# Normalising the edge blocks on ScalarE instead of VectorE in a graph attention layer

**Trace summary.** How to read it: one execution, slowest core, us unless ns; L and a number is a source line. 1 busy time by engine, 2 the same in 40 slices (tenths; PEclk the granted TensorE clock), 3 DMA queues, 4 the chain that set the end, 5 groups by cost and what they waited for, 6 DMA issues and landing times.

```text
span 2092.3 us, 61648 instructions
## 1 busy us (share of the span) xinstructions
PE 2016.0 (96%) x18894; PEld 1955.7 (93%) x18894; DVE 1514.7 (72%) x4919; ACT 1206.0 (58%) x2087; POOL 1343.7 (64%) x1696
## 2 busy tenths in 40 slices
PE   6999999999999995999999999999999999999994
PEld 6999999999999995999999999999999999999984
DVE  5888888888888885566667666766766766766763
ACT  4888888888888884344444444444444444444442
POOL 2444444444444445678888878888888887888852
PEclk9999999999999997999999999999999999999997
DMA  6999999999999997555566666666666666666631
GB/s 236 375 396 398 395 395 398 393 398 396 396 399 394 397 397 252 135 154 162 169 171 184 184 175 192 193 185 194 199 188 195 203 191 192 204 198 193 206 119 43
DMA packets 172736, 535.81 MB, mean 256 GB/s; under 512 B 57851, under 2 KB 86173, under 8 KB 172692
## 3 DMA queue, kind: packets, MB, share of 16 engines
q1 hardware_dynamic: 118420, 325.42, 43.2%
q0 software_dynamic: 54272, 209.83, 31.7%
HBM read 326.57 MB, written 235.18 MB: 268 GB/s over the span
## 4 chain that ended last, share of the span: by engine, by line
PE 56%; issue 2%; POOL 1%; DVE 1%; ACT 1%; DMA 0%; POOLq 0%; DVEq 0%; ACTq 0%
PE psum L577 13%; PE psum L608 13%; PE psum L602 13%; PE psum L621 7%; PE psum L587 6%; PE psum L654 2%; PE psum L624 1%; PE psum L644 1%; POOL xs L527 0%; ACT xdT L678 0%; DMA xd<-in_x_dram,idx 0%; POOL out_dram L563 0%; PE psum L646 0%; DVE res L718 0%; POOL rstd L556 0%
## 5 line engine op out<-in xcount | busy, mean ns | idle before, releaser
L236 PE MATMUL psum<-w_node,xT 128*128 128x130 f32 x4704 | 592.6, 275 | 2.4 <-DVE res L294 2.2
L236 PEld LDWEIGHTS psum<-w_node,xT 128*128 128x128 f32 x4704 | 558.6, 191 | 2.9 <-issue 2.4
L673 ACT COPY aggT<-psum 128x768 f32<-128x768 f32 x201 | 160.7, 800 | 596.1 <-PE psum L577 587.2
L355 POOL TENSOR_SCALAR negmean<-part 128x1 f32<-128x1 f32 x392 | 203.7, 520 | 402.7 <-DVE res L294 401.5
L264 ACT ACTIVATE junk<-res,negmean 128x768 f32<-128x768 f32 x392 | 367.3, 937 | 115.7 <-POOL negmean L355 115.7
L294 DVE SCALAR_TENSOR_TENSOR res<-psum,xin 128x384 f32<-128x384 f32 x784 | 402.1, 550 | 0.0
L808 DVE TENSOR_SCALAR res<-res,negmean,rstd 128x768 f32<-128x768 f32 x201 | 128.1, 679 | 289.1 <-POOL rstd L556 289.1
L247 PE MATMUL psum<-ident,xin 128*128 128x128 f32 x2352 | 321.8, 273 | 11.0 <-DMA xin<-in_x_dram 11.0
L577 PE MATMUL psum<-same,y 128*128 128x128 f32 x2412 | 315.8, 281 | 3.1 <-DVE y L738 3.1
L608 PE MATMUL psum<-w_agg,aggT 128*128 128x128 f32 x2412 | 312.1, 279 | 0.0
L272 ACT COPY xT<-psum 128x768 f32<-128x768 f32 x392 | 305.6, 780 | 7.8 <-PE psum L247 7.8
(11 more groups left out here) (84 smaller groups left out, 2352.2 us busy)
## 6 DMA issues: line engine op xcount, KB each, us to landing
xin<-in_x_dram SPq DMA_DIRECT2D x196, 768.0 KB, 7.3
out_dram<-res SPq DMA_DIRECT2D x195, 768.0 KB, 5.1
dst_row<-in_dst_rows_dram SPq DMA_DIRECT2D x100, 128.0 KB
apart<-apart_rows SPq DMA_DIRECT2D x201, 6.0 KB
xd<-in_x_dram,idx POOLq DMA_INDIRECT x201, 4.8
out_dram<-res,out_idx POOLq DMA_INDIRECT x201, 4.1
passed_terms<-wmd SPq DMA_DIRECT2D x200, 0.2 KB
edge_terms<-source_terms,idx POOLq DMA_INDIRECT x196, 3.1
```

Of the source, the lines that this page charges most:

```text
L236: last = nc.tensor.matmul(ps[:, c // 3, c % 3, :], xT[:, t % 2, c * P:(c + 1) * P], w_node[:, c, :], start=True, stop=True)
L355: nc.gpsimd.tensor_scalar(negmean[:, s, j, :], part[:, s, j, 0:1], part[:, s, j, 1:2], -1.0 / F, ALU.add, ALU.mult).then_inc(mean_ready, 1)
```

**Starting point.**

| | us |
|---|---|
| median of 3 runs | 2094.22 |
| lowest, highest | 2093.27, 2094.64 |
| profiled execution, its own time | 2094.15 |
| span of that execution | 2092.3 |
| TensorE busy in the span | 2016.0 (96%) |
| VectorE busy | 1514.7 (72%) |
| ScalarE busy | 1206.0 (58%) |
| GpSimd busy | 1343.7 (64%) |

**Reference program.**

```python
ft = einsum('nhd,ed->nhe', hh, W_fc)
e = leaky_relu(a1[src] + a2[dst], 0.2)          # a1, a2: ft times attn_l, attn_r
ee = exp(e - segment_max(e, dst)[dst])
alpha = ee / segment_sum(ee, dst)[dst]
agg = segment_sum(alpha[:, :, None] * ft[src], dst)
r = x + relu((hh @ W_res per head) + agg)
out = (r - mean(r)) / sqrt(var(r) + 1e-5)       # over the 768 features of a node
```

**Change tried.** A normalisation is (r + negmean) * rstd on a block of 128x768. Before, VectorE does it for both blocks of a pair. After, VectorE multiplies negmean by rstd for the pair (128x2), and ScalarE makes r * rstd + that product for each block, as the last work of its step.

```diff
+            shift2 = buf("shift2", [P, R, 1])
...
                 @block.scalar
...
                         if now:
                             square(now.blks[0])
+                        if before:
+                            act.wait_ge(shift_set, before.p + 1)
+                            for e in before.blks:
+                                nc.scalar.activation(res2[:, e.s, :], res2[:, e.s, :], ACT.Identity,
+                                                     bias=shift2[:, e.s, :], scale=rstd2[:, e.s, :]).then_inc(norm_set, 1)
                     walk(act, step)
...
                 @block.vector
...
-                    def normalise(b):
+                    def shift(b):
                         dve.wait_ge(rstd_set, b.p + 1)
-                        for e in b.blks:
-                            nc.vector.tensor_scalar(res2[:, e.s, :], res2[:, e.s, :], negmean2[:, e.s, :],
-                                                    rstd2[:, e.s, :], ALU.add, ALU.mult).then_inc(norm_set, 1)
+                        nc.vector.tensor_tensor(shift2[:, b.slots, 0], negmean2[:, b.slots, 0], rstd2[:, b.slots, 0],
+                                                ALU.mult).then_inc(shift_set, 1)
...
                         if before:
-                            normalise(before)
+                            shift(before)
                     walk(dve, step)
```

More of the change, by code:

```diff
@@ L427, in gnn_program @@
             (idx_set, out_idx_set, scaled_set, score_set, ahead_set, top_set, below_set, same_set, wm_set, rden_set,
-             den_set, alpha_set, var_set, rstd_set) = sems(
+             den_set, alpha_set, var_set, rstd_set, shift_set) = sems(
                 "idx_set out_idx_set scaled_set score_set ahead_set top_set below_set same_set wm_set rden_set "
-                "den_set alpha_set var_set rstd_set")
+                "den_set alpha_set var_set rstd_set shift_set")
             class Blk:
```

**After the run.** About level: a run takes 0.27% less time than it did.

| | before | after |
|---|---|---|
| median, us (9 runs each) | 2093.47 | 2088.69 |
| lowest, highest | 2092.95, 2094.64 | 2087.28, 2089.98 |
| profiled execution, its own time | 2094.15 | 2089.98 |
| its span | 2092.3 | 2088.0 |

The ratio is 0.9973, with a 95% interval of [0.9965, 0.9982]: the changed kernel is 4.8 us faster by the medians. The profiled execution of the changed kernel was the slowest of its nine.

A forecast was written before the change was run, and what follows sets the result against it. TensorE was taken to bound the edge stage, so only its waits could be won. Saving 2 to 6 us of them, with the last store 0.4 us later, took 3.2 us off 2094.2: 2091 us, range 2084 to 2098.

The forecast's parts named there:

- the same within 0.2%: Whole kernel: its time stays within 0.2% of before; chance 0.50, against 0.33 for faster and 0.17 for slower.
- TensorE sets the pace, only its waits can be won: Edge stage: TensorE busy 435.30 of 440 us; its waits are 4.7 us there, some 13 us over the stage's 1205 us.
- The chain root, normalisations, sum, L602 is tight, and shortens by 0.8 us: Step's end: GpSimd's rstd, VectorE's normalisations and sum, then TensorE's L602; with the product alone it ends some 0.8 us earlier.
- ScalarE gets two passes of 0.93 us and delays its next copy by 0.1 us, 0.7 us short of harm: ScalarE's step end: two added passes make the aggT copy some 0.1 us late, some 0.7 us before L608 reads it.
- The sum, 2 to 6 us of waits saved, of which 3.2 net were taken: Total over the edge stage: 2 to 6 us of TensorE's waits saved; with the later last store, 3.2 us off 2094.2.
- The last store is 0.4 us late: Kernel's end: the last block's store comes an estimated 0.4 us later, by the extra hop and the longer pass.
- The way to the slower side, a late root that makes ScalarE hold back its copy: Many pairs: rstd over 0.7 us later, aggT held back, TensorE stalls 0.1 us on 98 pairs: 2104 us; slower 0.17.

The follow-up runs named there:

- the idle tensor_scalar: Changed kernel plus two VectorE tensor_scalar passes of 128x768 on a spare tile, results unread, behind the small product: 2115.51 us, ratio 1.0099.

**Why the prediction was nearly right, and which step was too small.**

The forecast was 2091 us in a range of 2084 to 2098, with "the same within 0.2%" as the likeliest of three and faster at 0.33. The time came out at 2088.69, 4.8 us below the 2093.47 of before (0.23% by the medians, 0.27% by the ratio of the runs): inside the range, but faster by more than the 0.2% line, if narrowly: the interval of the ratio runs from 0.18% to 0.35%. That it came within 2.3 us of 2091 is partly luck: more waits were saved than forecast, and two losses that the forecast did not have took some of it back.

The main cause of the measured outcome is the delay between GpSimd's reciprocal root and VectorE's sum ahead of the projection. Before, two normalisations of 1.27 us stood in it, in every pair, and a ring hung on it: root, normalisations, sum, softmax, weighted rows, GpSimd's gathers, and the next root. A pair took 12.15 us on average before, two pauses of GpSimd included (12.12 without the 2.6 us that they cost); TensorE alone needs 12.04, the commonest time of a pair in the changed kernel. The changed kernel takes 12.08. That this delay is the cause is shown from three sides: with the normalisations kept on VectorE and only done one step later the kernel took 2085.2 us, with the root issued some 2.6 us earlier, ahead of two gathers instead of behind them, 2087.0 us, both against 2094.45; and with ScalarE normalising, but idle work of VectorE put where the normalisations had been, 2107.0 and 2115.5 us (two sums, or two operations like the normalisations). Moving work to ScalarE was therefore one way to clear the path and not what paid. How the ring closes, from the weighted rows to GpSimd's gathers, was read from the traces (the gather ends 0.89 us after them) and not tried by itself.

- **TensorE sets the pace, only its waits can be won:** right as a bound, but not the whole of it. TensorE was pulled along by the ring at almost its own rate, which a busy share of 99% does not tell from setting the pace. The Trainium skill ("Perfetto Trace Analysis", section "Tensor Engine Instruction (MATMUL, LD_WEIGHTS)") says that a matmul's reported end is an estimate. Here the waits shown as idle before the projection of the node rows (L602) were 2.1 us in 1000, and the spacing of its weight loads gives 5.8 us over the 1166 us of 96 pairs.
- **The chain root, normalisations, sum, L602 is tight, and shortens by 0.8 us:** right in place. From the root's end to the sum it shortened from 1.22 to 0.62 us on average (1.23 to 0.70 in the step shown), because TensorE then bounds the sum. The forecast's own durations, 1.27 less 0.15 us, differ by 1.1 us; it gave no reason for 0.8.
- **ScalarE gets two passes of 0.93 us and delays its next copy by 0.1 us, 0.7 us short of harm:** right in effect. A pass took 1.02 us, both together 1.95; the copy ended 0.76 us ahead of its reader.
- **The sum, 2 to 6 us of waits saved, of which 3.2 net were taken:** this is the step that missed, by size. Some 8 us of waits went: 5.8 at the projection that waits for the sum (2.6 of them in two steps where GpSimd paused and the next weight loads of TensorE came over 1.2 us late), and 2.5 at the transposes of the softmax weights (L644), which the forecast did not count. 2.2 us came anew, where TensorE waits for VectorE to copy the weights: the small variance operation ahead of that copy now takes 278 ns on average, before 162. Much the same, 2.3 us, appears with the normalisations kept on VectorE a step later, so it is not ScalarE's doing. Another 2.2 us were lost ahead of the second pair in the profiled execution, where TensorE's clock rose later; whether that is the change's doing is open.
- **The last store is 0.4 us late:** the end comes 0.7 us later, counted from the last block's weight sum, and the joining blocks ahead of it are 0.7 us quicker, since VectorE's softmax there no longer stands behind two normalisations. The tail is even.
- **The way to the slower side, a late root that makes ScalarE hold back its copy:** it did not come. From 1000 to 2000 us the weight loads of the projection that reads the copy (L608, then L609) had 17.7 us of idle time before them in the kernel before and 17.9 after. When GpSimd paused for 1.03 us near 1248 us, its next gather of source rows took 1.01 us where the step before had 1.49, and TensorE went on at its rate.

The store beside the normalisations took 1.44 us in the step shown. It is 1.05 us now, but that was not the gain: with ScalarE normalising and two idle sums on VectorE behind the product, the store took 1.02 us on average, as in the changed kernel, and the kernel 2107.0 us.

**What to carry to other kernels.**

Where the busiest engine runs at 99% and another has only short, even gaps, look for a ring that both are part of. If the time from one engine's result to the next engine's use is the same to 10 ns in every step, the use never waits for the busiest engine there, and the stretch may be part of such a ring, however little idle time stands beside it. It is a hint and no proof: in the kernel before it was 1.22 us in all 80 middle pairs, though 30 of 96 pairs ran at TensorE's own rate. Then compare the time of a step with the smallest spacing that the busiest engine ever reaches, and ask where in an in-order program the work may stand whose result nobody needs soon. Moving the normalisation one step later on its own engine gave all of the gain (2085.2 us), without another engine.

**What the runs showed of the hardware.**

- In the kernel before, an indirect gather that GpSimd issued while VectorE multiplied two SBUF tiles ended 0.88 to 0.91 us after VectorE's operation in all 78 cases of the middle pairs, whether it had started 0.15 or 0.48 us behind it. In the changed kernel, gathers that started only 0.01 to 0.02 us ahead of the operation's end took their usual 1.0 us. That made GpSimd's own durations of 1.0 to 1.7 us a sign of waiting.
- Which side loses is not told by who starts first in the trace. VectorE's first pass began ahead of GpSimd's operation each time: by 0.15 us in the kernel before, by 0.07 us with the idle tensor_scalar, by 0.14 us with the root issued earlier (medians of 80 pairs). In the first, the store was stretched to 1.45 us and both passes stayed at 0.68; in the other two, GpSimd's operation kept 1.05 and 1.07 us and VectorE's second pass grew to 0.89 and 0.91 us. What decides it no run shows.
- GpSimd paused for 1.0 to 1.5 us where 0.3 is usual in the traces of both kernels and of three of the four experiments, each time ahead of the same two of its 201 gathers of xd, the 74th and the 156th (1248 and 1746 us in the kernel before, 1255 and 1762 with the idle tensor_scalar). What it does there no run shows.
